# A six-sublayer transformer on one core: the linear cross-attention interleaved, and the order of lift and codes in the expert tiles changed

### What is the reference?

```python
# sublayer 3, each expert (w_q is ternary, the activations are rounded to 8-bit codes per row)
gate = bitlinear(x, gw); up = bitlinear(x, uw)
activated = up * jnp.square(jax.nn.relu(gate))
return bitlinear(activated, dw)

# sublayer 5: B=2, Sq=512, Sk=1024, 16 heads of 32, 64 features
q = heads(query, Wq, bq, Sq); k = heads(key, Wk, bk, Sk); v = heads(value, Wv, bv, Sk)
q_prime = relu(einsum('bhnd,fd->bhnf', q, Wqf))
k_prime = relu(einsum('bhnd,fd->bhnf', k, Wkf)) * attention_mask[:, None, :, None]
kv = einsum('bhnf,bhne->bhfe', k_prime, v)
qkv = einsum('bhmf,bhfe->bhme', q_prime, kv)
qk_sum = einsum('bhmf,bhf->bhm', q_prime, sum(k_prime, axis=2))[..., None]
out = (qkv / (qk_sum + 1e-08)) @ Wo.T + bo
```

### What was edited?

In the expert tiles, ScalarE's lift of tile n-1 stands ahead of both squares of tile n, and VectorE's codes of tile n-1 ahead of tile n's products. In the linear cross-attention, the layer-norm and turn of the input, the splits and the projections become one block: context in chunks of 512 columns, and key features, turns, values and query features in that order on TensorE. The core interleaves features, outer products and queries of both batches and turns its result itself; the output weight and the next sublayer's weights are loaded during the core, the latter into the place of the keys. Loops over batch and feature group on the engines are unrolled.

```diff
             for n in range(NT + 3):
-                if n < NT:
-                    square(n, 0)
                 if 1 <= n <= NT:
                     lift(n - 1)
                 if n < NT:
+                    square(n, 0)
                     square(n, 1)
                 if n >= 3:
                     take(n - 3)
@@ -1600,10 +1599,10 @@
                 V.tensor_scalar(AC[:, n % 2, :], Ar[:, n % 2, :], MAGIC, 127.0, ALU.subtract, ALU.min).then_inc(coded, 1)
             for n in range(NT):
+                if n >= 1:
+                    codes(n - 1)
                 inner(n)
                 largest(n)
-                if n >= 1:
-                    codes(n - 1)
                 floored(n)
                 factors(n)
             codes(NT - 1)
...
     VW = 2 * HD + 2
     with st:
-        y = c.XT[:].rearrange("p k t -> p (k t)").rearrange("p (t d) -> p t d", d=D)
+        tail = ExitStack()
+        tsb = lambda n, shape, dt=F32: tail.enter_context(nc.sbuf_tensor(f"lx_{n}", shape, dt))
+        Wo = tsb("Wo", [P, DT, D])
+        K = tsb("K", [P, DT * T2])
+        KP = K[:].bitcast(BF16).rearrange("p (a g t) -> p a g t", a=2, g=DT)
...
+        ffw = c.ffw = FfnWeights(nc, K, tail)
         with core:
-            K = csb("K", [P, DT * T2])
-            KP = K[:].bitcast(BF16).rearrange("p (a g t) -> p a g t", a=2, g=DT)
...
+                W = psb("W", [P, 2, 2, DT, D], BF16)
+                project_linear(c, C, X, W, K, KP, Q, V, Vt, BD, FD)
+            linear_core(c, KP, Q, Vt, BD, Wo, FD, HP, VW)
+        ffw.room(tsb)
+        project_and_norm(c, "lxo", c.XT, DT, Wo, c.row("l1x_bo"), last, ffw=ffw)
...
+def project_linear(c, C, X, W, K, KP, Q, V, Vt, BD, FD):
...
+    KX, QX = NK * DT, NQ * DT
+    WQ, WK, WV = 0, 0, 1
+    NP = 3 + NK + 1
+    BLOCKS = 2 * HG
+    TURN_AT, SPLIT_X_AT = 6, 7
+    SPLIT_AT = {0: 3, 1: 4, 2: 5, 3: 6}
+    NORM_AT = {3: 5, 4: 6, 5: 7, 6: 8, 7: 9}
...
+            def feature(x):
+                if x >= 4:
+                    pe.wait_ge(low, x - 3)
+                if x < KX:
+                    pe.wait_ge(part_lo, 2 + x // DT)
+                else:
+                    pe.wait_ge(part_lo, NP - 1)
+                    pe.wait_ge(x_lo, TT)
+                src, m, n = (C, WK, x // DT) if x < KX else (X, WQ, (x - KX) // DT)
+                g = x % DT
+                part_product(nc, bank[:, x % 4, :], lambda p, k: W[:, m, p, k, g * P:(g + 1) * P],
+                             lambda q, k: src[:, q, k, chunk(n)], DT).then_inc(made, 1)
...
+            def value(s):
+                pe.wait_ge(part_lo, 2 + NK)
+                if s >= 2:
+                    pe.wait_ge(v_out, s - 1)
+                part_product(nc, bank[:, 4 + s % 2, :], lambda p, k: C[:, p, k, s * P:(s + 1) * P],
+                             lambda q, k: W[:, WV, q, k, :], DT).then_inc(v_ok, 1)
+            def turn(t):
+                pe.wait_ge(normed, t + 1)
+                if t >= 2:
+                    pe.wait_ge(x_lo, t - 1)
+                for f in range(DT):
+                    mm = nc.tensor.transpose(pt[:, t % 2, f, :], c.X[:, t, f * P:(f + 1) * P], c.ident[:])
+                mm.then_inc(turned, 1)
+            for x in range(KX):
+                feature(x)
+                if 0 <= x - TURN_AT < TT:
+                    turn(x - TURN_AT)
+            for s in range(CT):
+                value(s)
+            for x in range(KX, KX + QX):
+                feature(x)
...
+            for t in range(3):
+                root_of(t)
+            for x in range(3):
+                part_high(x)
+            for x in range(KX):
+                if 0 <= x - SPLIT_X_AT < TT:
+                    x_high(x - SPLIT_X_AT)
+                feature_high(x)
+                if x in SPLIT_AT:
+                    part_high(SPLIT_AT[x])
+                for t, at in NORM_AT.items():
+                    if at == x:
+                        root_of(t)
+            act.wait_ge(made, KX)
+            part_high(NP - 1)
+            for x in range(KX, KX + QX):
+                feature_high(x)
...
+            for t in range(3):
+                measure(t)
+            for t in range(3):
+                finish(t)
+            for x in range(3):
+                part_low(x)
+            for x in range(KX):
+                if 0 <= x - SPLIT_X_AT < TT:
+                    x_low(x - SPLIT_X_AT)
+                feature_low(x)
+                if x in SPLIT_AT:
+                    part_low(SPLIT_AT[x])
+                for t, at in NORM_AT.items():
+                    if at == x:
+                        measure(t)
+                        finish(t)
+            part_low(NP - 1)
+            for s in range(CT):
+                dve.wait_ge(v_ok, s + 1)
+                V_.tensor_tensor(Vt[:, s, :, 0:2 * HD], bank[:, 4 + s % 2, :].rearrange("p (h c) -> p h c", h=H // 2), bv,
+                                 ALU.add).then_inc(v_out, 1)
+            for x in range(KX, KX + QX):
+                feature_low(x)
+def linear_core(c, KP, Q, Vt, BD, Wo, FD, HP, VW):
...
+    KR, YR = 3, 4
+    KV_LAG, Q_LAG, TURN_LAG = 2, BT, 2
...
+        @block.sync
+        def _(sp):
+            sp.dma_start(Wo[:], c.dram["l1x_wo"].rearrange("(k p) n -> p k n", p=P)).then_inc(w_in, 16)
+            sp.wait_ge(f_ok, CT)
+            ffw.load(sp, c.dram)
+            sp.wait_ge(w_in, 16)
...
+            def feature(t):
+                if t >= 2:
+                    pe.wait_ge(f_out, t - 1)
+                for g in range(DT):
+                    mm = part_product(nc, bank[:, 2 * (t % 2) + g // 2, (g % 2) * 256:(g % 2 + 1) * 256],
+                                      lambda p, k: KP[:, p, g, t * P:(t + 1) * P], lambda q, k: BD[:, q, 1, :], 1)
+                mm.then_inc(f_ok, 1)
+            def outer(t):
+                pe.wait_ge(f_out, t + 1)
+                if t == BT:
+                    pe.wait_ge(kv_out, 8)
                 for h in range(HP):
-                    for t in range(BT):
-                        mm = nc.tensor.matmul(bank[:, 4 + h // 4, (h % 4) * VW:(h % 4 + 1) * VW],
-                                              kf[:, t, h * P:(h + 1) * P],
-                                              Vt[:, bass.ds(b * BT + t, 1), h, :].rearrange("p a c -> p (a c)"),
-                                              start=(t == 0), stop=(t == BT - 1))
-                mm.then_inc(kv_ok, 1)
+                    mm = nc.tensor.matmul(bank[:, 4 + h // 4, (h % 4) * VW:(h % 4 + 1) * VW],
+                                          kf[:, t % KR, h * P:(h + 1) * P], Vt[:, t, h, :],
+                                          start=(t % BT == 0 and h % 4 == 0), stop=(t % BT == BT - 1),
+                                          skip_group_check=True)
+                mm.then_inc(kv_done, 1)
+            def query(n):
+                b, h = n // HP, n % HP
+                if n >= 2:
+                    pe.wait_ge(q_out, n - 1)
+                part_product(nc, bank[:, 6 + n % 2, :], lambda p, k: BD[:, p, 0, (h % 2) * P:(h % 2 + 1) * P],
+                             lambda q, k: Q[:, q, h // 2, b * S:(b + 1) * S], 1).then_inc(q_ok, 1)
+            def attend(t):
+                b, r = t // QB, t % QB
+                if t < 2:
+                    pe.wait_ge(f_out, CT - 1 + t)
+                else:
+                    pe.wait_ge(n_out, t - 1)
+                pe.wait_ge(q_out, (b + 1) * HP)
+                pe.wait_ge(kv_out, (b + 1) * 8)
                 for h in range(HP):
-                    pe.wait_ge(q_out, b * HP + (h + 1))
-                    part_product(nc, bank[:, 6 + h % 2, :], lambda p, k: BD[:, p, 0, (h % 2) * P:(h % 2 + 1) * P],
-                                 lambda q, k: Q[:, q, h // 2, bass.ds(b * S, S)], 1).then_inc(q_ok, 1)
-                pe.wait_ge(q_out, b * HP + (HP + 2))
-                pe.wait_ge(kv_out, b * 8 + 9)
-                for t in range(QB):
-                    pe.wait_ge(n_out, b * QB + (t + 1))
-                    for h in range(HP):
-                        mm = nc.tensor.matmul(bank[:, 2 * (t % 2) + h // 4, (h % 4) * VW:(h % 4 + 1) * VW],
-                                              qf[:, h, t * P:(t + 1) * P], kv[:, h, :], start=True, stop=True)
-                    mm.then_inc(n_ok, 1)
+                    mm = nc.tensor.matmul(bank[:, 2 * (t % 2) + h // 4, (h % 4) * VW:(h % 4 + 1) * VW],
+                                          qf[:, b, h, r * P:(r + 1) * P], kv[:, b, h, :], start=True, stop=True)
+                mm.then_inc(n_ok, 1)
+            def turn(t):
+                pe.wait_ge(n_out, t + 1)
+                if t < 2:
+                    pe.wait_ge(kv_out, B * 8)
+                else:
+                    pe.wait_ge(put, t - 1)
+                for f in range(DT):
+                    mm = nc.tensor.transpose(pt(t)[:, f, :], y[:, t % YR, f * P:(f + 1) * P], c.ident[:])
+                mm.then_inc(turned, 1)
+            for t in range(CT + KV_LAG):
```

(191 more changed lines are left out.)

67 lines of the change are left out of this document (6 added, 61 removed).

### What did one profiled run look like?

How to read it: one execution, slowest core, us unless ns; L and a number is a source line. 1 busy time by engine, 2 the same in 40 slices (tenths; PEclk the granted TensorE clock), 3 DMA queues, 4 the chain that set the end, 5 groups by cost and what they waited for, 6 DMA issues and landing times. The chain is left out here.

```text
span 2240.5 us, 27747 instructions
## 1 busy us (share of the span) xinstructions
PE 1725.2 (77%) x9206; PEld 874.4 (39%) x9206; DVE 1376.5 (61%) x2692; ACT 1129.1 (50%) x1871; POOL 266.9 (12%) x224
## 2 busy tenths in 40 slices
PE   8986688456666666655756399999997389988998
PEld 4543233223333333342322244545553134774444
DVE  2566487767777777563534678787876432234645
ACT  1775477357777677313535267666775321114411
POOL 0120033300000000111110522121201100001000
PEclk9988798755555555667979599999999789789999
DMA  7477687468989898554773457565753300002001
GB/s 305 152 259 266 215 281 272 118 128 162 161 161 161 161 164 158 131 205 126 181 165 90 126 118 145 100 138 105 145 93 76 118 20 0 1 0 75 1 1 38
DMA packets 541152, 298.24 MB, mean 133 GB/s; under 512 B 465888, under 2 KB 491360, under 8 KB 535776
## 3 DMA queue, kind: packets, MB, share of 16 engines
q1 hardware_dynamic: 535520, 277.65, 50.5%
q0 software_dynamic: 5504, 18.94, 3.0%
HBM read 136.72 MB, written 45.90 MB: 82 GB/s over the span
## 5 line engine op out<-in xcount | busy, mean ns | idle before, releaser
L1154 DVE TENSOR_REDUCE sm_half<-sm_M 128x1 f32<-128x1536 f32 x128 | 224.8, 1756 | 84.8 <-PE sm_M L1111 84.7
L1111 PE MATMUL sm_M<-room 96*128 96x512 bf16 x384 | 184.2, 617 | 117.7 <-ACT sm_count L1180 90.9
L1180 ACT ACTIVATE sm_count<-sm_M,sm_bias,sm_qs 128x1536 int16<-128x1536 f32 x128 | 207.6, 1622 | 0.0
L1180 ACT ACTIVATE sm_count<-sm_F,sm_bias,sm_qs 128x512 int16<-128x512 f32 x128 | 99.5, 777 | 132.7 <-DVE sm_bias L1166 131.2
L1772 PE MATMUL ca_bank<-ca_WH,ca_XH 128*128 128x512 bf16 x384 | 146.8, 382 | 12.2 <-DVE ca_G L1941 12.2
L1129 PEld LDWEIGHTS sm_O<-room,sm_codeT 128*128 128x128 f16 x2048 | 106.6, 112 | 111.0 <-issue 101.7
L1772 PE MATMUL ca_bank<-ca_WH,ca_XL 128*128 128x512 bf16 x384 | 146.7, 382 | 0.0
L1772 PE MATMUL ca_bank<-ca_WL,ca_XH 128*128 128x512 bf16 x384 | 146.7, 382 | 0.0
L1893 ACT ACTIVATE ca_e<-ca_bank,ca_bia,ca_rq 128x128 f32<-128x128 f32 (+3 forms) x128 | 78.7, 615 | 116.0 <-DVE ca_bia L1955 115.3
L1119 PE MATMUL sm_F<-room 96*128 96x512 bf16 x128 | 76.6, 598 | 60.4 <-ACT sm_count L1180 60.4
L2384 PE MATMUL ff_bank<-fw_X,fw_W 128*128 128x512 f16 x512 | 112.7, 383 | 0.0
(11 more groups left out here) (386 smaller groups left out, 3711.4 us busy)
## 6 DMA issues: line engine op xcount, KB each, us to landing
ternary<-room SPq DMA_DIRECT2D x24, 1024.0 KB, 5.0
room<-in_l0f_g SPq DMA_DIRECT2D x8, 2048.0 KB, 10.2
room<-in_l0f_u SPq DMA_DIRECT2D x8, 2048.0 KB, 9.8
room<-in_l0f_d SPq DMA_DIRECT2D x8, 2048.0 KB, 11.0
fx_TW<-ternary SPq DMA_DIRECT2D x4, 3072.0 KB, 10.5
fx_TW<-ternary POOLq DMA_DIRECT2D x24, 512.0 KB, 4.5
room<-key_parts SPq DMA_DIRECT2D x48, 128.0 KB, 2.9
slot_out<-ex_out SPq DMA_DIRECT2D x23, 256.0 KB, 2.2
```

The lines of the kernel that those rows point to most:

```text
L1111: mm = nc.tensor.matmul(pM[:, u % 2, q * 512:(q + 1) * 512], QS[:, u * P:(u + 1) * P], keys(u, FEW + q * 512), start=True, stop=True)
L1154: nc.vector.tensor_reduce(half[:, u, 0:1], pM[:, u % 2, :], AX.X, ALU.max).then_inc(m_max, 1)
L1180: nc.scalar.activation(count[:, u % 3, part], src, ACT.Exp, bias=bias[:, u:u + 1], scale=qs[:, u:u + 1], accum_out=esum[:, n, u:u + 1]).th ...
```

### What were the times without the change?

| what | before |
| --- | --- |
| device time, median of 3 runs | 2241.0 us |
| profiled execution's own time | 2242.28 us |
| span of that execution | 2240.5 us |
| TensorE matmul busy | 1725.2 us (77%) |
| VectorE busy | 1376.5 us (61%) |
| ScalarE busy | 1129.1 us (50%) |
| mean granted TensorE clock | 0.803 of full speed |

### Faster or slower?

New time over old: 0.968, so faster.

The changed kernel takes 2171.5 us (median of 4 runs, 2166.47 to 2175.16) where the kernel before takes 2242.18 on the same chip: a ratio of 0.968, 95% interval 0.965 to 0.972, some 71 us. The forecast was 2155 us, with a range of 2125 to 2190.

A forecast was written before the change was run, and what follows sets the result against it. Three stretches bound differently: serial work before the projections, the core partly at half clock, expert waits for codes, then late weights. 26 + 51 + 12 = 89 us off 2241 gives 2152, with clock loss 2155; range 2125 to 2190.

The forecast's parts named there:

- Ahead of and in the projections: Before and during the linear cross-attention projections: 34 us go before the first product, 8 us come back between products, 26 us left.
- The core with its turn: Linear cross-attention core and separate turn: 117.4 us become 66 at full clock by interleaving, 51 us less.
- the 30 us added for the rest: In the core, beside 36 us for sixteen context tiles: 10 for queries, 20 for eight attended tiles with turns and tail.
- That the clock stayed full: In the core: interleaved products priced at full clock, the outer products at 92 in 10 us, 0.87 us per tile.
- The expert tiles: Expert stage: codes a step earlier cut TensorE's 44.7 us of waits until serially loaded late weights limit; 12 us credited.
- A few microseconds of clock loss: Added to the whole kernel's sum, making 2152 us into 2155.
- The strongest way to slower: Projections and core: mixed float32 work holds TensorE at half clock, about 2315 us; chance of slower 0.03.

### Why was the prediction right, and where its sizes were off?

The direction and the place were right. The main cause of the measured 71 us is the linear cross-attention: with only its norm, splits and projections put back the kernel took 2193.8 us instead of 2171.5, and with only its core and separate turn put back 2202.6, 22 and 31 us (30 and 37 by the ratios to the kernel before of each sitting). In the two profiled executions 65.7 of 75.7 us lie there. The new order in the expert tiles is worth little: with the old order put back alone the kernel took 2174.3 us, 3 us more (8 by the ratios).

- **Ahead of and in the projections, 26 us were forecast.** The step was: one weight and a quarter of the context are enough for the first product, so 45.7 us shrink to 11.5, and turns and splits add 8. The traces show 13.5 and 4.8, a gain of 27.4. This held, with two misses of 2 and 3 us that cancel.
- **The core with its turn, 51 us were forecast, 38.3 came. This is the term that was mis-sized.** The step was that a context tile costs 2.27 us of products, with eight outer products at one record each, 0.87 us. Each of these float32 products stands in the trace as two records: that of the kernel before counts 256 for 16 tiles of 8 products (first line below). The row of one tile is 16 records, 1.74 us, and a tile takes 3.05 us. With that the prediction's own sum for the core, 16 tiles and the 30 us added for the rest, is 79 us, and the measured core is 79.1. The 30 us held in their parts too: the sixteen queries took 10.4 us where 10 were put, which leaves some 20 for the attended tiles with turns and the tail, as was put.
- **Where the core's 38 us come from.** About half is the granted clock. (The other lines below are TensorE's timeline in the core of the kernel before.) In the kernel before, the first batch's row of 128 outer records took 25.5 us at half clock against 14.5 for the second; the attended tiles behind it took 11.8 against 7.7, the queries 7.9 against 6.1, and the second batch's features 14.5 against 12.0. That is some 19 us, and the separate turn behind it ran partly at half clock as well (0.54 from 2022 to 2024 us); with the older core put back the same comparison gave some 15, the attended tiles at full that time. The changed core runs at full clock throughout. Mixing features and outer products is worth 3.7 us beside the clock. The rest, some 15 us, is what is left for the waits and the separate turn that are gone.

```profile
L2256 PE MATMUL lc_bank<-lx_V,lc_kf 128*128 x256 | 40.0, 337 | 3.2 <-DVE lc_kf L2299 3.2
```

```profile
1924.32 25.54 PE L2256 MATMUL lc_bank<-lx_V,lc_kf 128*128 x128 [1.58 <-DVE lc_kf L2299]
1949.65 7.88 PE L2091 MATMUL lc_bank<-lx_Q,lx_BD 128*128 x24
1958.38 11.81 PE L2270 MATMUL lc_bank<-lc_kv,lc_qf 128*128 128x66 f32 x64 [0.85 <-ACT lc_qf L2289]
...
1988.52 14.50 PE L2256 MATMUL lc_bank<-lx_V,lc_kf 128*128 x128 [1.58 <-DVE lc_kf L2299]
```

- **What keeps the clock full is only in part known.** It is not the mixing: with features and outer products grouped again but no idle time ahead of the row the core took 82.8 us, still at full clock. With seven outer products in a row it took 86.1 us, and with short pauses like the older core's put back into that order 105.8 us, 22.25 us instead of 12.62 in one of the two rows. That points to TensorE's idle time in and behind the features as what lets the clock fall, though it does not decide it: behind the same pause the other row took 12.72 us. With one execution of each order, and a fall behind four of eight such pauses against none in the four long rows without one, this is the likely cause and not a shown one. The changed core has no such idle time: while VectorE works on a tile's features, 1.28 us in either kernel, TensorE goes on with the outer products of an earlier tile. In the grouped core TensorE did not pause between its features or ahead of its long rows either; that its unrolled loops, without the 57 ns register instruction that the older core has ahead of each of VectorE's sixteen, made it so was not tried by itself. That the clock stayed full was forecast from one row, the second batch's at full clock; this was partly luck, since the runs with pauses show that one batch's row at full clock says nothing of the other's.
- **The expert tiles, 12 us were forecast.** The step was that earlier codes save waits until the late weights, which load one after another, become the limit. The limit is as described, only nearer: 24 pieces of 512 KB took 112 to 118 us from first to last issue in seven executions with the new order, and 114 and 117 in two with the old. Waits for codes fell from 44.7 to 24.4 us, waits for weights grew from 10.1 to 22.5. Only the 2.5 us before that row and the 3.2 behind it are left, about 6 us; the profiled executions of the two kernels show less, 2.6 from first gate to last down product. Here half or less of the 12 us came.
- **A few microseconds of clock loss** were added to the sum. In the core there was none; at its start the projection did run at a granted clock of 0.52 from 1760 to 1766 us, after an idle time of 14.6. That is hardly a new loss: the kernel before began its projections at 0.50 from 1803 to 1807 us.
- **The strongest way to slower**, half clock through projections and core, did not happen.

### What carries over to other kernels?

Count products as the trace counts them: before a row's mean is multiplied, hold its count against the program's, since a float32 product can stand there twice. When a stage alternates between engines with short waits, price the clock as well as the waits: in the one execution with them, pauses of 0.15 to 1.5 us that were worth 4 us by themselves came with 15 more through the clock. And where a serial load of weights runs beside a stage, look at its first and last issue first; a better order of the work beside it shortened here only what lies outside.

### What did the runs show of the hardware that had not been expected?

- TensorE can be busy without a break and stay at half clock: in the older core's row of 66-column float32 products it ran at 0.50 (1.2 GHz) for over 20 us, and the clock came back (2.4 GHz) only behind that row, among the wider bfloat16 products. It fell behind a pause of 1.6 us. The four unbroken rows of 112 records without a pause ahead of them, in two executions, all ran at full clock.
- The Trainium skill, "TensorE: Matmul & The Clock Gate", section "A second HAM failure mode: psum-queue depth-cycling", tells of another kernel, with bfloat16 products of 512 columns, in which short idle times between groups of products were frequent enough to let the clock swing. The runs with and without pauses agree in part: 22.25 against 12.62 us for the second batch's row, but 12.72 against 12.62 for the first's.
- The fall is not the same in each batch: the older core had it in the first in both executions, the grouped core with pauses once in the first (briefly) and, with the longer row, in the second. Nor is it the same from one execution to the next: behind the same 0.85 us pause the first batch's attended tiles took 11.8 us in the kernel before and 7.7 with the older core put back.
